# The routing product of a token tower turned round: stationary weights, moving tokens

## The edit

The routing product's operands swap: the routing weights (128x64) are now stationary and 256 tokens move, twice, into the two halves of the output's 128 rows. The logits lie turned, so sigmoid's result is stored turned (`scores_T`), turned back by two transposes, and copied to `scores`. ScalarE's plain copy of the tokens is cut in two, one for each half of the 256 values. TensorE issues the turn of the next step between the gate and the up product of this one.

```diff
+        scores_T = early.take(QT // 2 * P)
@@ turn, routing, up
                     for t in range(QT):
                         mm = nc.tensor.transpose(x_ps[:, c, t * P:(t + 1) * P], x[slot][:, t, c * P:(c + 1) * P], k.ident)
-                mm.then_inc(turned, 1)
+                    mm.then_inc(turned, 1)
 
             def routing(s, par):
-                need(pe, xT_ready, s)
                 if s == 0:
                     need(pe, probs_act, GROUPS - 1)
+                need(pe, sigmoid_done, s - 1)
+                for n, c in enumerate(reversed(range(DH))):
+                    need(pe, xT_ready, DH * s + n)
+                    for half in range(2):
+                        mm = nc.tensor.matmul(route_ps[half * E:(half + 1) * E, 0:QT // 2 * P], route[:, c, :],
+                                              xT[par][:, c, half * QT // 2 * P:(half + 1) * QT // 2 * P],
+                                              start=n == 0, stop=n == DH - 1)
+                mm.then_inc(route_mm, 1)
+
+            def scores_turn(s):
+
+                need(pe, sigmoid_done, s)
                 need(pe, scores_ready, s - 1)
-                for t in range(QT):
-                    for c in range(DH):
-                        mm = nc.tensor.matmul(route_ps[:, t * E:(t + 1) * E], xT[par][:, c, t * P:(t + 1) * P], route[:, c, :],
-                                              start=c == 0, stop=c == DH - 1)
-                mm.then_inc(route_mm, 1)
-
-            def up(s, par, f):
+                for u in range(QT // 2):
+                    mm = nc.tensor.transpose(route_ps[:, QE + u * P:QE + (u + 1) * P], scores_T[:, u * P:(u + 1) * P], k.ident)
+                mm.then_inc(scores_turned, 1)
+
+            def up(s, par, f, which=(0, 1)):
@@
-                for ps, o, ready in ((gate_ps, 0, gate_mm), (up_ps, D, up_mm)):
+                for i in which:
+                    ps, o, ready = ((gate_ps, 0, gate_mm), (up_ps, D, up_mm))[i]
@@ TensorE's order
                     routing(0, 0)
                     values(g)
+                    scores_turn(0)
@@
-                up(s, par, 1)
+                up(s, par, 1, which=(0,))
                 if more:
                     turn(s + 1, (s + 1) % ROUND)
+                up(s, par, 1, which=(1,))
                 if s + 3 < STEPS:
                     low_bins(s + 3)
                 if more:
                     routing(s + 1, nxt)
                 down_product(s, par, (0, 1), turned_later=int(more))
                 if more:
+                    scores_turn(s + 1)
                     up(s + 1, nxt, 0)
@@ ScalarE
             def turn_copy(s, par, which=(0, 1)):
-                need(act, turned, s)
                 need(act, up_mm, 2 * s - 3)
-                for i in which:
-                    to, ready = ((xT[par], xT_ready), (xT_hi[par], hi_ready))[i]
-                    nc.scalar.activation(to[:, :, :].rearrange("p c n -> p (c n)"),
-                                         x_ps[:, :, :].rearrange("p c n -> p (c n)"), ACT.Copy).then_inc(ready, 1)
-
-            def score(s, par):
+                if 0 in which:
+                    for n, c in enumerate(reversed(range(DH))):
+                        need(act, turned, DH * s + n)
+                        nc.scalar.activation(xT[par][:, c, :], x_ps[:, c, :], ACT.Copy).then_inc(xT_ready, 1)
+                if 1 in which:
+                    nc.scalar.activation(xT_hi[par][:, :, :].rearrange("p c n -> p (c n)"),
+                                         x_ps[:, :, :].rearrange("p c n -> p (c n)"), ACT.Copy).then_inc(hi_ready, 1)
+
+            def score(s):
                 need(act, route_mm, s)
+                need(act, scores_turned, s - 1)
+                nc.scalar.activation(scores_T, route_ps[:, 0:QT // 2 * P], ACT.Sigmoid).then_inc(sigmoid_done, 1)
+
+                nc.scalar.activation(silu_table, k.cols[:, 4:5], ACT.Silu)
+
+            def scores_copy(s, par):
+                need(act, scores_turned, s)
                 need(act, weighted, s - 2)
-                nc.scalar.activation(scores[par][:, :], route_ps[:, 0:QE], ACT.Sigmoid).then_inc(scores_ready, 1)
-
-                nc.scalar.activation(silu_table, k.cols[:, 4:5], ACT.Silu)
+                nc.scalar.activation(scores[par].rearrange("p (h u e) -> p u h e", h=2, u=QT // 2),
+                                     route_ps[:, QE:2 * QE].rearrange("p (u h e) -> p u h e", h=2, u=QT // 2), ACT.Copy
+                                     ).then_inc(scores_ready, 1)
@@ ScalarE's order
             for s in range(STEPS):
                 silu_fn(s, 1)
+                if s + 1 < STEPS:
+                    turn_copy(s + 1, (s + 1) % 2)
+                    score(s + 1)
                 if s > 0:
                     count_copy(s - 1)
                 if s + 1 < STEPS:
-                    turn_copy(s + 1, (s + 1) % 2)
-                    score(s + 1, (s + 1) % 2)
+                    scores_copy(s + 1, (s + 1) % 2)
                     silu_fn(s + 1, 0)
```

More of the change, by code:

```diff
@@ L487, in stage_main @@
          chosen, counts_mm, counted, gate_mm, up_mm, silu_done, hidden_ready, down_mm, out_ready, weighted, rows_ready,
-         pow_done, weights_split) = st.sems(
+         pow_done, weights_split, sigmoid_done, scores_turned) = st.sems(
             "low_mm h_ready var_ready rstd_ready x_ready turned xT_ready hi_ready lo_ready route_mm scores_ready "
             "chosen counts_mm counted gate_mm up_mm silu_done hidden_ready down_mm out_ready weighted rows_ready "
-            "pow_done weights_split")
+            "pow_done weights_split sigmoid_done scores_turned")
         w_loaded = st.sems(" ".join(f"w_loaded{i}" for i in range(W_RING)))
@@ L1330, in _ @@
                     values_copy(g)
-            score(0, 0)
+            score(0)
+            scores_copy(0, 0)
             silu_fn(0, 0)
```

## What the kernel has to compute

```python
logits = x_flat @ gate_weight.T              # T x 256 by 256 x 64 experts
scores = sigmoid(logits)
sfc = scores + e_bias
# the best 4 of 8 groups by the sum of their top two, then the top 8 experts of those
topk_w = take_along_axis(scores, topk_idx, 1)
topk_w = topk_w / (topk_w.sum(-1) + 1e-20) * 2.5
# experts: at most 256 tokens each, down(silu(w1 x) * (w3 x)), weighted and summed
# shared expert, on every token:
shared = (silu(x @ shared_gate.T) * (x @ shared_up.T)) @ shared_down.T
```

## The kernel as it stood

| | |
|---|---|
| time, median of 3 | 1127.32 us (1124.48 to 1128.91) |
| profiled execution | 1124.5 us, span 1122.7 us |
| TensorE busy | 894.2 us (80%) |
| VectorE busy | 666.0 us (59%) |
| ScalarE busy | 513.5 us (46%) |
| GpSimd busy | 531.6 us (47%) |
| granted TensorE clock, whole span | 0.914 |
| granted TensorE clock, 510 to 650 us (routing steps) | 1.00 |

### Its profile

How to read it: one execution, slowest core, us unless ns; L and a number is a source line. 1 busy time by engine, 2 the same in 40 slices (tenths; PEclk the granted TensorE clock), 3 DMA queues, 4 the chain that set the end, 5 groups by cost and what they waited for, 6 DMA issues and landing times.

```text
span 1122.7 us, 16694 instructions
## 1 busy us (share of the span) xinstructions
PE 894.2 (80%) x5192; PEld 696.2 (62%) x5192; DVE 666.0 (59%) x2176; ACT 513.5 (46%) x1249; POOL 531.6 (47%) x461
## 2 busy tenths in 40 slices
PE   5999488999999999999999976766666565576661
PEld 4888355666668886888888855555545444455451
DVE  6777487999948878799889974223222232222310
ACT  4112355766566656776777642323233232233320
POOL 3221655656200000122222216878777778887773
PEclk9999599999999999999999987888788998988886
DMA  6111443333100000122222256777766777867763
GB/s 219 38 38 56 141 143 124 101 98 97 46 1 11 1 1 1 43 86 86 86 86 86 86 174 132 155 147 151 141 143 145 146 154 149 148 145 146 153 126 37
DMA packets 66258, 114.10 MB, mean 102 GB/s; under 512 B 8256, under 2 KB 46016, under 8 KB 66176
## 3 DMA queue, kind: packets, MB, share of 16 engines
q0 software_dynamic: 29776, 55.07, 26.4%
q1 hardware_dynamic: 36400, 58.03, 15.8%
HBM read 72.84 MB, written 40.24 MB: 101 GB/s over the span
## 4 chain that ended last, share of the span: by engine, by line
PE 40%; POOL 18%; issue 18%; ACT 5%; DMA 4%; DVE 3%; POOLq 1%; DVEq 0%; ACTq 0%
POOL out_rows L711 9%; POOL z L700 8%; PE m_ps_B L942 8%; PE m_ps_A L953 5%; PE m_ps_B L779 4%; PE m_ps_A L738 3%; PE m_ps_B L925 3%; PE m_ps_B L789 2%; PE m_ps_A L808 2%; PE m_ps_A L889 2%; PE m_ps_B L790 2%; DMA out_rows<-z,scatter_idx 2%; DMA m_arena<-code_table,idx 1%; ACT m_arena L1228 1%; PE m_ps_A L765 1%
## 5 line engine op out<-in xcount | busy, mean ns | idle before, releaser
L711 POOL DMA_INDIRECT out_rows<-z,scatter_idx x128 | 204.8, 1600 | 60.7 <-issue 48.0
L1609 DVE TENSOR_TENSOR z<-m_ps_B,z 128x256 f32<-128x256 f32 x64 | 27.2, 424 | 295.1 <-PE m_ps_B L1025 290.1
L1010 PE MATMUL m_ps_A<-const,z 128*128 128x128 f32 x256 | 47.3, 313 | 143.0 <-DMA z<-token_rows,gather_idx 143.0
L700 POOL DMA_INDIRECT z<-token_rows,gather_idx x128 | 137.0, 1070 | 43.5 <-issue 38.5
L1025 PE MATMUL m_ps_B<-z 128*128 128x256 f32 x512 | 156.7, 461 | 0.7 <-ACT z L1264 0.7
L1378 DVE SCALAR_TENSOR_TENSOR m_arena<-m_arena,bw_dw 128x232 f32<-128x232 f32 x384 | 144.9, 451 | 13.5 <-ACT m_arena L1141 13.5
L648 POOL DMA_INDIRECT m_arena<-code_table,idx x64 | 110.6, 1728 | 66.7 <-PE m_ps_B L790 48.0
L1025 PEld LDWEIGHTS m_ps_B<-z 128*128 128x128 f32 x512 | 120.6, 241 | 31.9 <-ACT z L1264 9.2
L1264 ACT ACTIVATE z<-m_ps_A 128x512 f32<-128x512 f32 x64 | 38.2, 597 | 207.4 <-PE m_ps_A L1010 207.4
L1010 PEld LDWEIGHTS m_ps_A<-const,z 128*128 128x128 f32 x256 | 30.3, 154 | 151.6 <-DMA z<-token_rows,gather_idx 151.3
L662 POOL TENSOR_SCALAR m_arena<-m_arena 128x4 f32<-128x4 f32 x16 | 3.9, 243 | 206.4 <-DVE m_arena L1463 206.4
(11 more groups left out here) (178 smaller groups left out, 1969.9 us busy)
## 6 DMA issues: line engine op xcount, KB each, us to landing
z<-in_experts SPq DMA_DIRECT2D x64, 384.0 KB, 4.1
token_rows<-m_arena SPq DMA_DIRECT2D x16, 648.0 KB, 3.5
out_rows<-m_arena SPq DMA_DIRECT2D x16, 512.0 KB, 4.7
code_table<-z SPq DMA_DIRECT2D x16, 256.0 KB, 2.0
z<-in_codes_T SPq DMA_DIRECT2D x4, 512.0 KB, 8.0
z<-token_rows,gather_idx POOLq DMA_INDIRECT x128, 4.2
out_rows<-z,scatter_idx POOLq DMA_INDIRECT x128, 3.9
z<-in_tok_W SPq DMA_DIRECT2D x4, 256.0 KB, 5.8
```

The source lines that it names most:

```text
L700: nc.gpsimd.indirect_dma_start(ex[s % X_RING][:, hf, :], None, k.token_rows[:, :], bass.IndirectOffsetOnAxis(ap=k.gather_idx[:, s, hf:hf + ...
L711: nc.gpsimd.indirect_dma_start(out[:, :], bass.IndirectOffsetOnAxis(ap=k.scatter_idx[:, s, hf:hf + 1], axis=0), ey[s % Y_RING][:, hf, :], ...
L1010: mm = nc.tensor.transpose(ex_ps[s % 2][:, h * CAP + hf * P:h * CAP + (hf + 1) * P], ex[s % X_RING][:, hf, h * P:(h + 1) * P], k.ident)
```

## Timing with the edit

Run time went down by 0.88%.

The changed kernel took 1118.66 us (median of 15 runs, 1114.70 to 1124.93), against 1128.91 us (1124.48 to 1135.05) for the kernel before in the same sessions. The ratio is 0.9912, 95% interval 0.9892 to 0.9932: about 10 us faster. The profiled execution's span is 1116.9 us.

A forecast was written before the change was run, and what follows sets the result against it. TensorE was taken to set the step, with VectorE nearly full: 1.2 us saved a step, less 0.4 us for new waits, nets 0.8 us x 15 steps = 12 us, giving 1115 us, range 1107 to 1125.

The forecast's parts named there:

- 15 alike steps: Routing stage: a net saving of 0.8 us in each of 15 steps, 12 us in all.
- The product itself: Route product on TensorE: 2.00 us becomes 0.98 plus 0.22 for two more transposes, saving 0.8 us a step.
- The covered wait: TensorE's wait for ScalarE's 1.03 us token copy: six up passes cover it, credited 0.4 us a step beside low_bins.
- The charge for new waits: Later up product and later scores make their consumers and the next SiLU wait: 0.4 us a step taken back.
- VectorE's own order: VectorE, busy 12.0 us a step: its order of work allows a step of about 12.2 us.
- ScalarE's extra work: ScalarE, busy 18.43 of 25.00 us: has room for the extra copy, about 0.6 us a step in all.

## Review

### Why the prediction was right in the total, and which of its steps missed

The forecast was 12 us of gain, 1115 us. The kernel gained about 10 us (1118.66 against 1128.91 us, ratio 0.9912, 0.9892 to 0.9932), inside the forecast's range. The main cause, and the largest term of it, is that the new route product's two halves run side by side on TensorE, which sets the length of a routing step: the product fell from 2.00 to 1.01 us. A full step, one that also holds `low_bins` (a small product for a later step), fell from 13.42 to 12.80 us, which is 7.4 us over the twelve of them. With both halves sent to the same 64 rows, in as many passes (the logits of half the tokens are then missing), the product took 1.87 us, a step 13.62 us, and the kernel 1129.48 us: all of the gain was gone.

That run does not price the swap, for without side by side it is dearer than the old product. The old product under the new order (the turn between gate and up products, ScalarE's copy of the tokens in two halves) took 1123.33 us. By the medians the swap is thus worth 4.7 us, after what it loses in the first step, and the new order with the halved copies 5.5 us (interval 2.9 to 10.0), most of it in the last three steps by the profiles.

That the total came so near is partly luck. Fifteen steps of 0.62 us would be 9.3 us; the first step lost 3.15 us, and the last three gained 4.0 us, 2.1 more than three such steps. The forecast counted 15 alike steps and looked at neither end.

- **The product itself: right, with one term short.** The forecast read from an earlier product of 64 rows that passes of 256 columns would take 0.12 us each, 0.98 us in all; 1.01 us was measured. It put the two transposes at 0.22 us, as measured. It missed that the down product behind the half-width passes takes 1.93 us instead of 1.78. The saving is 2.00 - 1.01 - 0.22 - 0.15 = 0.62 us a step, not 0.8, and that is the whole difference between the steps before and after.
- **The covered wait: wrong for the full steps.** The forecast saw that `low_bins` filled most of TensorE's wait for ScalarE's copy of the turned tokens (1.03 us), and still credited 0.4 us a step to the up passes put into it. But the `low_bins` passes (1.06 us) had filled all of that wait; now they are paid for openly. With the old product under the new order a full step was 13.31 us, 0.11 less than before. With the new product, and the up product issued in one piece ahead of the turn as before, it was 12.75 us, no longer than with the new order. The wait was real only in the last steps, which have no `low_bins`: TensorE stood idle 1.11 us in each of two, and the last three took 37.26 us before and 33.28 after. The halved copies with the new order gave nearly all of that even under the old product (33.57 us).
- **The charge for new waits: wrong in a full step.** The forecast took back 0.4 us a step because VectorE, nearly full, would wait for the later up product. It had read that VectorE waited little for gate and up products before; from 474 to 624 us it waited 13.1 us for them in 11 waits, about 1.2 us a step. In the changed kernel it waits 0.57 us, here up to the end of the up passes at 604.53 us:

```profile
604.62 0.69 DVE L1389 TENSOR_TENSOR bw_pw<-m_ps_B,bw_gate_w 128x512 f32<-128x512 f32 x1 [0.57 <-issue]
```

So its slack shrank and wasn't used up. TensorE stays busy 25.00 of 25.00 us; with the up product in one piece, which takes the turn out of VectorE's wait, the step was only 0.05 us shorter. The charge was not far off, though: in the first step without `low_bins`, which TensorE could have ended sooner, VectorE did hold it up, by 0.54 us, and the step took 12.54 us. No run shows the 12.2 us that the forecast gave to VectorE's own order. Credit, too large by at least 0.3 us, and charge, too large by 0.4 us, nearly cancelled, and that is luck as well.
- **ScalarE's extra work: a little short, without effect.** The forecast put it at 0.6 us a step; the scores' copy alone takes 0.75 us. In a full step TensorE waits for none of it.
- **The first step: not in the sum.** Turning the first scores back ahead of the gate and up products made TensorE wait 2.38 us for sigmoid, and the 12 passes behind took 4.59 us instead of 3.02 at a granted clock of 0.63; 3.15 us were lost by the first count. With that turn moved behind those products the stretch took 23.45 us instead of 27.49, and the kernel 1116.16 us, though the intervals of the two times overlap.

The Trainium skill, "TensorEngine Tiling (Array Packing)", section "Performance Considerations", names this very change: where the moving operand is 64 wide or less, swap it with the stationary one and tile the columns in two; its "Overview" gives up to twice the speed. The trace agrees: 1.87 us with the halves behind one another, 1.01 us side by side, 1.85 times as fast.

Part of the 4.0 us at the end is the clock. In the profile of the kernel before, the first two steps without `low_bins` have the same passes and the same wait of 1.11 us, but took 13.45 and 15.09 us: behind the second wait the granted clock was 0.66 from 650 to 655 us, and the down product there took 1.6 us longer than elsewhere. That leaves some 2.4 us for the waits and the shorter product. What stays open is how often the clock falls there, as there is one profile of each kernel. The differences of the times and the stage's end also differ by up to 2.5 us; the times of one kernel spread over 10 us, but no run shows where the 2.5 us lie.

### What to carry to other kernels

A product that moves only 64 columns against full 128-column weights is a candidate: here it took 0.125 us a pass where 256 columns at full width took 0.22, and its weight loads were busy 1.86 of its 2.00 us, which suggests, though no run shows it, that the loads set it. Swapping the operands and giving two halves of the output to 64 stationary columns each halved it (2.00 to 1.01 us), at the price of a turn back (0.22 us) and a slower product behind it (0.15 us). Before crediting a hidden wait, look at what already fills it, since that work is paid for once the wait is gone. And price the first and the last round of a pipeline on their own: here the first lost 3.15 us and the last three gained 4.0 us, beside 7.4 us from the twelve steps between.

### What the runs showed of the hardware

Full-width passes took longer right behind half-width ones. The down product's share of the chain is 1.93 us behind the half-width route product, with its halves side by side, 1.92 us with them one behind the other, and 1.78 us behind the old product of full width. The rows of the trace for the route product in the changed kernel, over all steps (durations in ns: least, median, most; then TensorE's weight loads' idle time before it, us and times):

```profile
L926 PEld LDWEIGHTS m_ps_B<-m_arena,route x128: 132/137/137, 444.8 to 643.3; 128*64 128x64 f32 x128
...
  issue: 5.2, 16
```

The weight loads stood idle 0.33 us on average before each route product, which mostly follows the 32-row passes of `low_bins`, without waiting for any engine. In a full step at 606 us they stood idle 0.39 us before the down product behind it. The Trainium skill, "TensorEngine Tiling (Array Packing)", section "Tiling Modes", says that a switch of the tiling mode drains TensorE; these gaps agree with that. One place shows no such gap: in the first step of the kernel before, the weight loads of a half-width product (at 446.60 us) began 0.07 us behind the last of the full-width route product. So the rows do not settle when the gap is paid.

The granted clock behind an idle stretch isn't the same each time. After the 2.38 us wait in the first step these are the busy times and the granted clock (the column after GpSimd's busy time) of the changed kernel, and of the kernel with the up product in one piece ahead of the turn, which waited as long:

```profile
450.60:455.20 4.60, 4.60 (x15) 3.64 (x16) 0.00 (x0) 3.98 (x8) 1.48 (x3) 0.63 0.00 0
```

```profile
452.30:455.40 3.10, 3.07 (x15) 2.56 (x16) 0.00 (x0) 2.96 (x6) 1.49 (x3) 1.00 0.00 0
```

At 0.63 the 12 gate and up passes took 4.59 us, at 1.00 they took 3.01. The kernel with the halves not side by side, whose first step is that of the changed kernel, waited 2.38 us too; its clock was 0.64 from 451.40 to 456.00 us, and the passes took 4.35 us. So in two of three profiles the clock fell behind the same wait, and that cost another 1.3 to 1.6 us.
